# Three moves in the issue order of a scan kernel: state additions, one GpSimd addition, one group of squares

**Trace summary.** One profiled execution on the slowest core, in us unless ns is written; L12 is line 12 of the kernel. 1 busy time (PEld: TensorE's weight loads), 2 busy tenths in 40 slices (PEclk: granted clock), 3 DMA queues, 4 the chain that ended last, 5 costly groups with the idle time before them and its releaser, 6 DMA issues. The chain is left out here.

```text
span 416.5 us, 4347 instructions
## 1 busy us (share of the span) xinstructions
PE 327.4 (79%) x1257; PEld 194.1 (47%) x1257; DVE 308.6 (74%) x360; ACT 232.7 (56%) x519; POOL 282.6 (68%) x201
## 2 busy tenths in 40 slices
PE   8823976697899589698859777688886798789974
PEld 3311432223644244354424354455674566668854
DVE  4799986989968985999898698999983156414431
ACT  4456594534489937768783737737661354223321
POOL 2527835799856598889969789965887033744571
PEclk9975895869699978989989989998898599957955
DMA  5196999799778948668986567999510720000000
GB/s 105 24 312 232 254 263 374 294 241 368 254 275 271 320 157 289 198 166 325 328 273 216 192 192 236 275 384 262 98 30 15 197 69 4 14 10 17 12 5 7
DMA packets 43986, 78.68 MB, mean 189 GB/s; under 512 B 16050, under 2 KB 26093, under 8 KB 43962
## 3 DMA queue, kind: packets, MB, share of 16 engines
q1 hardware_dynamic: 41066, 73.88, 56.7%
q0 software_dynamic: 2896, 4.53, 3.9%
HBM read 72.30 MB, written 7.54 MB: 192 GB/s over the span
## 5 line engine op out<-in xcount | busy, mean ns | idle before, releaser
L518 POOL TENSOR_TENSOR prod<-h,csb 128x1024 f32<-128x1024 f32 (+1 forms) x64 | 144.9, 2268 | 40.1 <-DVE h L1317 18.4
L982 PE MATMUL Yp<-prod,ident 128*128 128x512 f32 (+1 forms) x256 | 130.5, 641 | 38.9 <-POOL prod L518 38.8
L1317 DVE TENSOR_TENSOR_SCAN h<-dA,Bp 128x1024 f32<-128x1024 f32 (+2 forms) x58 | 119.8, 2065 | 10.5 <-ACT dA L696 5.2
L982 PEld LDWEIGHTS Yp<-prod,ident 128*128 128x128 f32 x256 | 49.8, 210 | 105.1 <-POOL prod L518 58.6
L1276 DVE TENSOR_TENSOR Bp<-Cp,bsb 128x1024 f32<-128x1024 f32 (+1 forms) x58 | 67.8, 1168 | 7.0 <-DMA bsb<-bc_rows 4.7
L696 ACT ACTIVATE dA<-delta,aneg 128x1024 f32<-128x1024 f32 (+1 forms) x58 | 62.7, 1091 | 10.6 <-DVE h L1317 6.3
L614 POOL DMA_INDIRECT out_dram<-dA,csb x30 | 29.9, 995 | 39.6 <-DVE dA L1508 32.0
L557 POOL DMA_INDIRECT slots<-rows_,slot x30 | 30.1, 1005 | 6.5 <-issue 6.4
L1494 DVE TENSOR_TENSOR dA<-Bp,b2s 128x320 f32<-128x320 f32 (+1 forms) x8 | 3.8, 475 | 35.4 <-remote 19.5
L1152 PE MATMUL Cp<-prod,w1s 128*128 128x384 f32 (+1 forms) x64 | 24.9, 507 | 3.6 <-issue 2.9
L1166 PEld LDWEIGHTS Bp<-w2s,prod 128*128 128x128 f32 x152 | 20.8, 216 | 2.5 <-issue 1.3
(11 more groups left out here) (290 smaller groups left out, 611.7 us busy)
## 6 DMA issues: line engine op xcount, KB each, us to landing
bsb<-bc_rows SPq DMA_DIRECT2D x48, 512.0 KB, 6.3
csb<-bc_rows SPq DMA_DIRECT2D x48, 512.0 KB, 5.9
bsb<-bc_rows SPq DMA_DIRECT2D x16, 384.0 KB, 5.2
csb<-bc_rows SPq DMA_DIRECT2D x16, 384.0 KB, 6.3
slots<-fill POOLq DMA_DIRECT2D x1, 2600.0 KB
csb<-slots SPq DMA_DIRECT2D x6, 325.0 KB, 5.6
bcs<-bc_rows SPq DMA_DIRECT2D x2, 512.0 KB, 11.8
xs_in<-in_x_dram SPq DMA_DIRECT2D x1, 768.0 KB, 5.6
```

What stands on the lines that cost most here:

```text
L518: po.tensor_tensor(prod[:, k % 4, c], h[:, k % 3, c], csb[:, k % CSLOTS, c], ALU.mult).then_inc(s_pP, 1)
L982: ins = te_.matmul(Yp[:, c], idn, prod[:, k % 4, c], start=False, stop=(n == 15), skip_group_check=True)
L1317: ins = ve.tensor_tensor_scan(h[:, k % 3, c], decays, drives, h[:, k % 3, c.start - 1:c.start] if i else 0.0, ALU.mult, ALU.add)
```

**Timings so far.**

| | before |
|---|---|
| median time, 3 runs | 419.21 us |
| profiled execution | 418.23 us, span 416.5 us |
| mean granted TensorE clock | 0.85 |
| PE busy | 327.4 us (79%) |
| DVE busy | 308.6 us (74%) |
| ACT busy | 232.7 us (56%) |
| POOL busy | 282.6 us (68%) |

**Computes.**

```
delta = softplus(dt @ dt_proj_w.T + dt_proj_b)        # front
for each of 16 states n:
    h_n[t] = exp(delta[t] * A_n) * h_n[t-1] + delta[t] * u[t] * B_n[t]
    y[t]  += h_n[t] * C_n[t]
y = (y + u * D) * silu(z)                             # back, from here on
x = x + proj(layer_norm(out_proj(y) + skip * x_norm))
logits = layer_norm(x) @ gate_w + gate_b              # picks an expert for each token
out = x + prob * expert(layer_norm(x))                # after all images
```

**Change tried.** GpSimd's addition of relu and exp in the front moves from step 10 to step 7 and gets a wait for ScalarE's exp of its own. On ScalarE, stage 10 of the back (the squares and a copy, run in step 11) goes ahead of front(v+1, 11), which copies the second half of the gate. On TensorE the addition of state n-1 in step n becomes that of state n-2, behind the pieces of front and back of that step; states 14 and 15 of a unit are added in step 15 and in step 0 of the next unit. Among themselves the pieces of back and front change places in steps 8, 9 and 10 (before: back first from step 5 on; now only in steps 5, 6 and 11).

```diff
--- before.py
+++ after.py
@@ -521,7 +521,8 @@
                 if n == 9:
                     pool.wait_ge(f_ln, f + 1)
                     po.tensor_tensor(tabs[:, :], yt_free[:, :], tabs[:, :], ALU.subtract).then_inc(f_less, 1)
-                if n == 10:
+                if n == 7:
+                    pool.wait_ge(f_exp, f + 2)
                     po.tensor_tensor(trel[:, :], trel[:, :], ex[:, :], ALU.add).then_inc(f_high, 1)
                 if n == 12:
                     pool.wait_ge(f_pick, f + 1)
@@ -665,7 +666,7 @@
                     ac.activation(trel[:, HB[q]], bank(f, "step", q), ACT.Relu, bias=dtb[:, :]).then_inc(f_am, 1)
                 if n == 6:
                     act.drain()
-                    ac.activation(ex[:, :], tabs[:, :], ACT.Exp, scale=-1.0)
+                    ac.activation(ex[:, :], tabs[:, :], ACT.Exp, scale=-1.0).then_inc(f_exp, 1)
                 if n == 7:
                     act.drain()
                     ac.activation(yt_free[:, :], ex[:, :], ACT.Copy, bias=1.0)
@@ -844,14 +845,15 @@
                         decay_pooled(v, n + 1)
                     if v == CARRY and n:
                         carry(n - 1)
-                    if v and n < 8:
-                        back(v - 1, n)
+                    if v and (n < 8 or n == 11):
+                        for stage in place(v - 1, n):
+                            back(v - 1, stage)
                     if v + 1 < B:
                         front(v + 1, n)
                     if v == CARRY and n == 7:
                         ac.activation(at(sz, B - 1), at(sz, B - 1), ACT.Silu).then_inc(f_gate, 1)
                         act_set()
-                    if v and n >= 8:
+                    if v and n >= 8 and n != 11:
                         for stage in place(v - 1, n):
                             back(v - 1, stage)
             for n in range(8):
@@ -1111,13 +1113,9 @@
             pe.wait_ge(w_ready, 1)
             for v in range(LAST):
                 for n in range(16):
-                    if n > 4:
-                        if v and n == 5:
-                            back(v - 1, 5)
-                        add_state(v, n - 1)
-                        if v and n > 5:
-                            for stage in place(v - 1, n):
-                                back(v - 1, stage)
+                    if v and n in (5, 6, 11):
+                        for stage in place(v - 1, n):
+                            back(v - 1, stage)
                     if v + 1 < B:
                         front(v + 1, n)
                         if n == 1:
@@ -1126,10 +1124,13 @@
                             pe.wait_ge(f_xcr, v + 1)
                     if n == 0 and v:
                         add_state(v - 1, 15)
-                    if 0 < n < 5:
-                        if v:
-                            back(v - 1, n)
-                        add_state(v, n - 1)
+                    if v and n and n not in (5, 6, 11):
+                        for stage in place(v - 1, n):
+                            back(v - 1, stage)
+                    if n > 1:
+                        add_state(v, n - 2)
+                    if n == 15:
+                        add_state(v, 14)
             def turn(i):
                 e, k0, k1 = CHUNKS[i]
                 pe.wait_ge(e_in[e], 16)
```

**Effect.** The edit saved 4.2% of the run time.

The changed kernel took 402.04 us (median of 4 runs, 399.55 to 403.46) against 419.0 us on the same chip (418.09 to 421.41). The ratio is 0.958, 95% interval 0.952 to 0.964: 17 us less, twice the 8.5 forecast.

What follows compares the result with a forecast made beforehand. VectorE was taken to bound the unit loop; 8.6 us for logits and about 1.4 for products make 10, less 1.5 for GpSimd, so 419.2 - 8.5 = 410.7 us, range 406.5 to 415.5.

Steps and rivals of the forecast that it cites:

- VectorE bounds the loop and waits for late logits: Unit loop: VectorE busy 58.05 of 66 us, waiting three times for gate logits, 8.8 us, of which 8.6 come back.
- The sum of 10 us, logits and products alone: VectorE's waits in the unit loop: 8.6 of 8.8 us for logits plus about 1.4 of 1.6 for products return.
- 1.5 us taken off for GpSimd: Step 7: GpSimd waits for ScalarE's exp ahead of its product, and its 56.73 us of work nearly fill the shortened period.
- The rival of the forecast, 421 us: GpSimd's exp wait delays product 7 past state 10's scan, about 4 us per unit, 12 against 10; slower by over 1%: 0.05.
- 1.4 us for moving GpSimd's addition: GpSimd's addition leaves the stretch where two products follow it at once, removing about 1.4 of VectorE's 1.6 us product waits.
- GpSimd's own wait for the logarithm: On GpSimd, the moved addition was to fill idle time while the logarithm is awaited; no separate size given.
- The squares ahead of the copy, 0.60 us in the forecast: On ScalarE, running the squares ahead of the copy takes 0.60 us more off the chain to the logits.

**Why the prediction was right in its direction and half the size.**

**The main cause, shown.** The kernel became 17 us faster because TensorE's additions no longer stand, with their wait for GpSimd's newest product, ahead of the small matmuls that ScalarE and VectorE need. With the TensorE part of the change alone the kernel took 400.7 us, 0.961 of the kernel before; the whole change measured 0.958 (402.0 against 419.0 us), and the other two parts without it 1.009 (422.1 us). What counts in that part is how old the newest product is that a small matmul stands behind. Before, it was the one just made. With the additions moved behind the small matmuls but no state later, or a state later but still ahead of them, it is one state older, and the kernels took 0.969 and 0.971 of the time before. With both it is two states older: 0.961, and 0.965 with the small matmuls in their old order among themselves. The intervals overlap (0.955 to 0.967 against 0.963 to 0.975), so the worth of the second state isn't settled.

**VectorE bounds the loop and waits for late logits: right.** The forecast read 8.8 us of waits for them, traced them back to TensorE standing for a product of GpSimd, and counted 8.6 back; all 8.8 were gone.

**The sum of 10 us, logits and products alone: this is the step that failed, by a missing term.** Before the change VectorE also waited 5.2 us for ScalarE's decays. The forecast saw ScalarE stand for the gate matmul, and followed that only to the logits. But ScalarE's decays stand in the same in-order list as its copies of TensorE's results, so whatever held TensorE held the decays too. All six of these waits come behind such a copy. In unit 0 before the change it was the gate's:

```profile
86.44 0.60 ACT L686 ACTIVATE sz<-M 128x512 f32<-128x512 f32 x1 [6.08 <-PE M L968]
86.93 1.14 ACT L696 ACTIVATE dA<-delta,aneg 128x1024 f32<-128x1024 f32 x1
88.20 2.29 DVE L1317 TENSOR_TENSOR_SCAN h<-dA,Bp 128x1024 f32<-128x1024 f32 x1 [0.74 <-ACT dA L696]
```

Three of the six, 2.3 us, are of this kind. The other 2.9 us stand behind copies of other results of TensorE, as here in unit 2 (between the copy and the decay ScalarE was busy without a gap):

```profile
192.16 0.60 ACT L747 ACTIVATE bT<-M 65x512 f32<-65x512 f32 x1 [1.29 <-PE M L1014]
...
197.58 1.15 ACT L696 ACTIVATE dA<-delta,aneg 128x1024 f32<-128x1024 f32 x1
...
198.86 2.29 DVE L1317 TENSOR_TENSOR_SCAN h<-dA,Bp 128x1024 f32<-128x1024 f32 x1 [1.07 <-ACT dA L696]
```

With the additions moved behind the small matmuls in steps 9 to 12 alone, this wait and its like in unit 1, 1.07 us each, stayed, and the four others went. With the whole change ScalarE's waits for the gate matmul fell from 25.5 to 0.3 us and those for the transposes of the second example (L1014) from 3.2 to 0.3 us, and all 5.2 us were gone; another 1.2 us went from the waits for second-half decays (4.6 to 3.4 us). The term was in the list of VectorE's waits before the change, and was not added.

The Trainium skill says the same of the lists, in "PSUM — Partial Sum Buffer", section "Engine vs sequencer instructions": the queues of ScalarE, VectorE and GpSimd are strict FIFO, and TensorE's matmuls start and complete in program order. The traces agree: with GpSimd's and ScalarE's parts alone one wait went through four engines in turn, as 4.95, 5.53, 4.79 and 3.65 us.

**1.5 us taken off for GpSimd: wrong, but from a real wait.** GpSimd was to stand in step 7 for ScalarE's exp, and to be short of room. It did stand there, 4.9 us in unit 1 and 3.8 us in unit 2, and its busy time in the window from 156 to 222 us rose from 56.73 to 59.54 of 66 us; VectorE waited for none of it. (The profile books the 4.9 us to a scan of VectorE, but the exp ended at 128.17 us and the addition started at 128.24.) The rival of the forecast, 421 us because this wait makes a product late for a scan, did not come: with the whole change no scan waited for a product. A loss from the same wait, by another path, is what the moves on GpSimd and ScalarE give without TensorE's: 422.1 us, with 0.4 us of waits for products, but 11.4 us for decays against 5.2 us before. (No run parts GpSimd's move from ScalarE's there.) With TensorE's additions later the late product is still in time.

**1.4 us for moving GpSimd's addition: wrong cause.** GpSimd's own wait for the logarithm did go, as forecast, from 10.4 us to nothing. But with its addition left in step 10 VectorE's wait for products fell to 0.2 us all the same, once TensorE's order was changed. The squares ahead of the copy, 0.60 us in the forecast, bought nothing that can be told either: in unit 2 the logits then end over 3 us before they are asked for.

| term | forecast | by the traces |
|---|---|---|
| logits | 8.6 us | 8.8 us |
| products | 1.4 us | 1.6 us |
| GpSimd's wait in step 7, its load | -1.5 us | nothing |
| ScalarE's decays, both kinds | not in the sum | 6.4 us |
| other waits of VectorE | not in the sum | 1.2 us |
| gaps that no row books | not in the sum | -0.6 us |
| more work of VectorE | not in the sum | -1.4 us |
| loop | 8.5 us | 16.0 us |

**What stays open.** TensorE's clock rose from 0.87 to 0.90 over the loop. After the 4.56 us for which it stood in unit 2 before the change, four addition matmuls took 3.44 us at a granted clock of 0.53, near the lower level of 1.2 GHz; in the same steps after the change they took 1.98 us at 1.00, 2.4 GHz. How much of the 16 us is clock and how much order no run separates; with the additions behind the small matmuls but no state later, the clock of the whole run was the highest, 0.881, and the time no better than the change's.

**What to carry to other kernels.**

List every wait of the engine that bounds the stage before summing, and ask of each whether the instruction to be moved stands anywhere ahead of its releaser, through as many in-order engines as it takes; the longest wait is only one exit of the same jam. An operation that nobody needs soon, here the addition, whose products have 4 buffers, belongs as late as its buffers allow, behind all that others wait for, and in every step: done in four steps of sixteen, the wait came back at the next hand-over (8.8 us less for the logits, 6.9 us more for the ranks). A move that puts a new wait on one engine, like GpSimd's here, should be timed with and without its companions, as the moves on GpSimd and ScalarE were 1% slower without TensorE's and harmless beside it.

**What the runs showed of the hardware that was not expected.**

VectorE's predicated copy of a fixed shape, 128 x 1024, had no fixed time, though it waited for nothing. All three calls, in the list by line of before and then of after (calls, busy us, mean ns, idle before):

```profile
L1269 DVE COPY_PREDICATED tabs<-small,te 128x1024 f32<-128x1024 uint8 x3 | 6.0, 1983 | 0.0
```

```profile
L1270 DVE COPY_PREDICATED tabs<-small,te 128x1024 f32<-128x1024 uint8 x3 | 8.3, 2761 | 0.0
```

The shortest of these calls took 1.292 us, the longest 3.131 us. In unit 1 before the change the copy started first and GpSimd's product second, and it was the product that grew, from 2.35 to 3.38 us:

```profile
148.96 1.29 DVE L1269 COPY_PREDICATED tabs<-small,te 128x1024 f32<-128x1024 uint8 x1
149.04 5.69 POOL L518 TENSOR_TENSOR prod<-h,csb 128x1024 f32<-128x1024 f32 x2
```

(the row holds two products; the first alone is 3.38 us). In the first unit before, the copy started at 81.42 us inside a GpSimd addition that ran from 80.53 to 82.86 us, and took 2.61 us: the 1.44 us to the addition's end, and then 1.2. The Trainium skill, "SBUF — State Buffer", section "Who interferes with whom", has it that the two engines share a pair of ports under an exclusive lock, that a VectorE instruction with two SBUF inputs and a GpSimd instruction that reads SBUF contend for it, and that the order of issue decides who blocks. Both cases agree: whichever started first kept its usual time, and the other was longer by about what the first had left (1.0 us of 1.2, and 1.3 us of 1.44).

A third case does not fit so simply. In the kernel with the additions behind the small matmuls but no state later a copy took 5.10 us:

```profile
201.22 6.97 POOL L518 TENSOR_TENSOR prod<-h,csb 128x1024 f32<-128x1024 f32 x3
204.25 5.10 DVE L1268 COPY_PREDICATED tabs<-small,te 128x1024 f32<-128x1024 uint8 x1
```

By thirds of the row (an estimate) it started inside the second of three products without a gap between them, and it ended 1.2 us after the third. So the third product, which started after the copy, still went ahead of it. After the change two of the three copies started among such products and one inside a single product, and together they took 2.3 us more; VectorE's busy time in the loop rose by 1.4 us though its work is the same.
